# Four-stage conditional layer on eight cores: a mask laid over stored sums in parts 1 and 2, and the bias added in place in PSUM

**Profile.** One profiled execution on the slowest core, in us unless ns is written; L12 is line 12 of the kernel. 1 busy time (PEld: TensorE's weight loads), 2 busy tenths in 40 slices (PEclk: granted clock), 3 DMA queues, 4 the chain that ended last, 5 costly groups with the idle time before them and its releaser, 6 DMA issues.

```text
span 157.4 us, 2616 instructions; the slowest of 8 cores (156.6 to 157.4 us)
## 1 busy us (share of the span) xinstructions
PE 150.3 (95%) x830; PEld 129.4 (82%) x830; DVE 92.0 (58%) x134; ACT 73.4 (47%) x125; POOL 72.1 (46%) x64
## 2 busy tenths in 40 slices
PE   5889999999999999999999999999999999999991
PEld 4679999888888888888878888888887888888880
DVE  1789437845889938314269973151521284869881
ACT  3034793575417474039983430443423112696560
POOL 3683068648981978750089831333323040025302
PEclk9999999999999999999999999999999999999998
DMA  3949889993959994451006024010000000000113
GB/s 92 286 130 325 202 231 249 282 324 122 256 121 207 293 282 156 104 162 71 0 5 195 0 74 92 4 52 0 0 0 2 4 0 0 0 0 0 71 67 133
DMA packets 6860, 18.09 MB, mean 115 GB/s; under 512 B 1232, under 2 KB 1760, under 8 KB 6592
## 3 DMA queue, kind: packets, MB, share of 16 engines
q1 hardware_dynamic: 5008, 11.52, 25.4%
q0 software_dynamic: 1696, 6.37, 14.5%
q10 hardware_dynamic: 144, 0.04, 0.2%
HBM read 16.88 MB, written 1.05 MB: 114 GB/s over the span
## 4 chain that ended last, share of the span: by engine, by line
PE 74%; issue 6%; DMA 5%; ACT 4%; POOL 4%; DVE 3%; POOLq 1%; ACTq 0%; DVEq 0%
PE turn L928 43%; PE xp L928 21%; PE rank L928 8%; DMA w3raw<-w3t,idx 3%; DMA idt<-ids 2%; POOL w3raw L400 2%; POOL actr L417 2%; ACT w3h L605 2%; ACT bdh L493 1%; PE xp L1018 1%; PE turn L937 1%; DVE w0sel L698 1%; POOLq L101 1%; ACT actr L493 1%; DVE w0pick L350 1%
## 5 line engine op out<-in xcount | busy, mean ns | idle before, releaser
L928 PE MATMUL turn<-xth,wgh 128*128 128x512 f32 (+1 forms) x88 | 34.6, 393 | 0.0
L928 PE MATMUL turn<-xth,wgl 128*128 128x512 f32 (+1 forms) x88 | 34.5, 392 | 0.0
L928 PE MATMUL turn<-xtl,wgh 128*128 128x512 f32 (+1 forms) x88 | 34.3, 390 | 0.0
L417 POOL TENSOR_TENSOR actr<-actf,actr 128x512 fp32r<-128x512 f32 (+1 forms) x11 | 16.5, 1504 | 27.6 <-ACT actr L493 27.6
L928 PE MATMUL xp<-wdh,actr 128*128 128x512 f32 (+3 forms) x98 | 28.2, 371 | 0.4 <-POOL actr L417 0.4
L693 DVE TENSOR_TENSOR actf<-turn,sil 128x512 f32<-128x512 f32 (+1 forms) x11 | 7.6, 688 | 31.7 <-PE turn L928 30.1
L417 POOL TENSOR_TENSOR btl<-btraw,bth 128x512 fp32r<-128x512 f32 (+1 forms) x11 | 15.6, 1418 | 16.7 <-ACT bth L493 16.7
L675 DVE TENSOR_TENSOR wgl<-wgraw,wgh 128x1024 fp32r<-128x1024 f32 (+1 forms) x11 | 16.2, 1469 | 8.4 <-ACT wgh L493 8.2
L521 ACT ACTIVATE sil<-turn 128x512 f32<-128x512 f32 (+1 forms) x11 | 6.6, 596 | 29.8 <-PE turn L928 29.8
L928 PEld LDWEIGHTS xp<-wdh,actr 128*128 128x128 f32 (+1 forms) x98 | 17.3, 189 | 3.3 <-issue 0.5
L928 PEld LDWEIGHTS turn<-xtl,wgh 128*128 128x128 f32 (+1 forms) x88 | 16.3, 185 | 3.8
(11 more groups left out here) (155 smaller groups left out, 277.4 us busy)
## 6 DMA issues: line engine op xcount, KB each, us to landing
wgraw<-wgu_t SPq DMA_DIRECT2D x10, 512.0 KB
wdraw<-wd_t SPq DMA_DIRECT2D x10, 256.0 KB
xraw<-x SPq DMA_DIRECT2D x2, 512.0 KB, 6.0
out<-fo SPq DMA_DIRECT2D x3, 256.0 KB, 2.0
wgraw<-wgu_t SPq DMA_DIRECT2D x1, 384.0 KB
w0raw<-w0t SPq DMA_DIRECT2D x1, 272.0 KB, 3.5
b1raw<-b1t SPq DMA_DIRECT2D x1, 256.0 KB
a1raw<-a1t SPq DMA_DIRECT2D x1, 256.0 KB
```

The costliest lines, as they stand in the source:

```text
L417: nc.gpsimd.tensor_tensor(dst, src, f(high), ALU.subtract).then_inc(s, 1)
L928: return nc.tensor.matmul(dst, stat, mov, start=start, stop=stop, skip_group_check=True)
```

**Timings so far.**

| quantity | value |
| --- | --- |
| time, median of 3 runs (range) | 159.66 us (159.21 to 160.16) |
| profiled execution: its own time / its span | 159.05 us / 157.4 us |
| spans of the eight cores | 156.6 to 157.4 us |
| granted TensorE clock, mean of a core | 0.995 to 1.000 |
| TensorE matmuls busy | 150.3 us (95%) |
| VectorE / ScalarE / GpSimd busy | 92.0 / 73.4 / 72.1 us |

**Computes.**

```python
def _L3_cond_ref(x, session_ids, channel_counts, seq_lens, W_sess, b_sess, W2, b2):
    cmask = (jnp.arange(x.shape[1])[None, :] < channel_counts[:, None]).astype(x.dtype)
    xm = x * cmask[:, :, None]
    W = W_sess[session_ids]
    b = b_sess[session_ids]
    h = jnp.einsum('bct,bch->bht', xm, W) + b[:, :, None]
    h = jax.nn.gelu(h, approximate=False)
    out = jnp.einsum('bht,hs->bst', h, W2) + b2[None, :, None]
    tmask = (jnp.arange(x.shape[2])[None, :] < seq_lens[:, None]).astype(x.dtype)
    return out * tmask[:, None, :]

x = x + _L0_cond_ref(...)      # 32x32 weights, one of 16 per entry
x = x + _L1_cond_ref(...)      # rank 16 adapter, one of 8
x = x + _L2_cond_ref(...)      # gated MLP, 512 -> 1376 -> 512, with adapters; its result is x3
x = x + _L3_cond_ref(x, ...)   # out = x3 + mask * (W2 gelu(W_sess x3 + b_sess) + b2)
```

**Change tried.** Parts 1 and 2 take the way of parts 3 and 4: VectorE or ScalarE copies x3 into `fo` first, b2 is added to x3 in PSUM in place by a VectorE operation (`add_b2`, now for parts 1 to 4, in the place of the two matmuls with ones), layer 3's second matmul accumulates onto it, and the sum is laid over `fo` by predicate. GpSimd's residual for part 2 and VectorE's for part 1 go, and so do bias and mask as an operation of their own there; part 0 keeps both. The kept sums of part 4 are copied out and written back to PSUM by ScalarE, where before they were split in two halves and put back by two matmuls with the identity. The stores leave in the order 0, 1, 2, 3, 4 (before: 0, 1, 3, 2, 4). The loads and tables for the ones and the identity go.

```diff
@@ -148,8 +145,8 @@
         xth, xtl = sb("xth", [P, KH, NT], R32), sb("xtl", [P, KH, NT], R32)
         place = at(at_x)
         tmask = place("tmask", [P, G, T], F32)
-        kept_h, kept_l = place("kept_h", [P, T // 2], R32), place("kept_l", [P, T // 2], R32)
-        x3f = place("x3f", [P, G - 1, T], F32)
+        kept = place("kept", [P, T // 2], F32)
+        x3f = place("x3f", [P, T], F32)
 
         tm = sb("tm", [P, NT], F32)
         t1h, t1l = sb("t1h", [P, NT], R32), sb("t1l", [P, NT], R32)
@@ -223,10 +220,6 @@
             g, a, w = PARTS[n]
             return xp[:, 0, 0:w] if n == LATE else xp[:, g, a:a + w]
 
-        def x3_kept(n):
-
-            return x3f[:, n, :] if n < G - 1 else x3_sums(n)
-
         def steps_of(n):
             _, a, w = PARTS[n]
             return slice(a, a + w)
@@ -240,9 +233,7 @@
 
         def mlp_out(n):
 
-            if n < G - 1:
-                return hidden(n, 0)
-            return x3_sums(n)
+            return x3_sums(n) if n else hidden(0, 0)
 
         def second_low(n):
 
...
@@ -380,16 +371,17 @@
             load_wd(0)
             for dst, src in ((w2raw, w2t), (b2col, b2t)):
                 sp.dma_start(dst[:], src).then_inc(d_small, 16)
-            sp.dma_start(b2row[:], b2r).then_inc(d_b2r, 16)
             for c in range(1, FC):
                 if c + 1 < FC:
                     load_wgu(c + 1)
                 load_wd(c)
 
-            for n in (0, 1, 3, 2, LATE):
+            for n in range(LATE + 1):
                 g = PARTS[n][0]
-
-                sp.wait_ge(*{0: (s_f2, 1), 1: (s_f2_dve, 1), 2: (s_f2, 2)}.get(n, (s_f2_last, n - G + 2)))
+                if n == 0:
+                    sp.wait_ge(s_f2, 1)
+                else:
+                    sp.wait_ge(s_f2_last, n)
                 sp.dma_start(out[g * P:(g + 1) * P, steps_of(n)], fo[:, g, steps_of(n)]).then_inc(d_out[g % 2], 16)
             for i, done in enumerate(d_out):
                 sp.wait_ge(done, 16 * len([g for g, _, _ in PARTS if g % 2 == i]))
@@ -461,12 +453,6 @@
                                    allow_small_or_imprecise_dtypes=True).then_inc(s_steps, 1)
                     pool.wait_ge(s_w2h, 1)
                     low(w2l[:], w2raw[:], w2h[:], s_w2l)
-                    pool.wait_ge(s_b2h, 1)
-                    pool.wait_ge(s_w2l, 1)
-                    low(b2parts[CH:2 * CH], b2row[CH:2 * CH], b2parts[CH:2 * CH], s_b2l)
-                    pool.wait_ge(s_steps, 1)
-                    pool.wait_ge(s_b2l, 1)
-                    nc.gpsimd.tensor_scalar(ones[:], steps[:, 0:T // 2], 0.0, None, ALU.is_ge).then_inc(s_ones, 1)
 
             def gelu_low(n):
 
@@ -476,16 +462,14 @@
                     pool.wait_ge(s_o, before(n) + 1)
                 low(gl[:, g % 2, 1, t], graw[:, g % 2, 1, t], gh[:, g % 2, 1, t], second_low(n)[0])
 
-            def residual(n):
-
-                pool.wait_ge(s_f1, n + 1)
-                nc.gpsimd.tensor_tensor(fo[:, n, :], x3_kept(n), fo[:, n, :], ALU.add).then_inc(s_f2, 1)
+            def residual():
+
+                pool.wait_ge(s_f1, 1)
+                nc.gpsimd.tensor_tensor(fo[:, 0, :], x3f[:], fo[:, 0, :], ALU.add).then_inc(s_f2, 1)
 
             gelu_low(0)
             gelu_low(1)
-            residual(0)
-            pool.wait_ge(s_gl_dve, 2)
-            residual(2)
+            residual()
 
         @block.scalar
         def _(act):
@@ -589,14 +573,9 @@
                 if c + 1 < FC:
                     b_high(c + 1)
                 wd_high(c)
-                if c == 1:
-                    act.wait_ge(s_ident, 1)
-                    copy(identr[:], ident[:], s_identr)
                 if c == 2:
                     act.wait_ge(d_small, 32)
                     copy(w2h[:], w2raw[:], s_w2h)
-                    act.wait_ge(d_b2r, 16)
-                    copy(b2parts[:], b2row[:], s_b2h)
                 if c == B3_AT + 1:
                     act.wait_ge(d_w3, 16 * 2 * G)
                     act.wait_ge(s_btl, EARLY)
@@ -617,7 +596,7 @@
 
             act.wait_ge(s_up, FC)
             act.wait_ge(s_down, NOW)
-            copy(kept_h[:], xp[:, G - 1, steps_of(LATE)], s_kept_h)
+            copy(kept[:], xp[:, G - 1, steps_of(LATE)], s_kept)
             for odd in range(2):
                 act.wait_ge(s_tdm, odd + 1)
                 copy(tokens(td[side(odd)], odd), tokens(tm[side(odd)], odd), s_tdh)
@@ -649,6 +628,9 @@
                     act.wait_ge(s_o, before(n) + 1)
                 copy(gh[:, g % 2, 1, t], graw[:, g % 2, 1, t], s_gh[1])
 
+            def under(n):
+                copy(fo[:, PARTS[n][0], steps_of(n)], x3_sums(n), s_under)
+
             x3_high(0)
             x3_high(1)
             gelu(0)
@@ -656,11 +638,16 @@
             gelu(1)
             gelu_high(1)
             x3_high(2)
+            act.wait_ge(s_kept, 1)
+            act.wait_ge(s_x3f, 1)
+            copy(x3_sums(LATE), kept[:], s_moved)
             x3_high(3)
+            act.wait_ge(s_x3l, 6)
+            under(2)
             gelu(2)
             gelu_high(2)
-            act.wait_ge(s_x3l, 2 * G)
-            copy(fo[:, G - 1, steps_of(G - 1)], x3_sums(G - 1), s_under)
+            act.wait_ge(s_x3l, 8)
+            under(3)
             act.wait_ge(s_x3, LATE + 1)
             copy(x3whole[:], x3_sums(LATE), s_x3whole)
             gelu(3)
@@ -835,8 +822,6 @@
             dve.wait_ge(s_up, FC)
             for g in range(G):
                 nc.vector.tensor_scalar(tmask[:, g, :], steps[:], seqf[:, g:g + 1], None, ALU.is_lt).then_inc(s_tmask, 1)
-            dve.wait_ge(s_kept_h, 1)
-            low(kept_l[:], xp[:, G - 1, steps_of(LATE)], kept_h[:], s_kept)
             dve.wait_ge(s_down, FC)
             def td_mask(odd):
                 nc.vector.scalar_tensor_tensor(
@@ -855,7 +840,7 @@
 
             def x3_keep(n):
                 dve.wait_ge(s_x3, n + 1)
-                nc.vector.tensor_copy(x3_kept(n), x3_sums(n)).then_inc(s_x3f, 1)
+                nc.vector.tensor_copy(fo[:, 1, :] if n else x3f[:], x3_sums(n)).then_inc(s_x3f, 1)
 
             def x3_low(n):
                 g, t, src = PARTS[n][0], steps_of(n), x3_sums(n)
@@ -881,21 +866,30 @@
                     dve.wait_ge(s_gh[h], n + 1)
                     low(gl[:, g % 2, h, t], graw[:, g % 2, h, t], gh[:, g % 2, h, t], second_low(n)[0] if h else s_gl[0])
 
-            def bias_and_mask(n):
+            def bias_and_mask():
+                dve.wait_ge(d_small, 32)
+                dve.wait_ge(s_o, 1)
+                dve.wait_ge(s_tmask, 1)
+                nc.vector.scalar_tensor_tensor(out=fo[:, 0, :], in0=mlp_out(0), scalar=b2col[:, 0:1],
+                                               in1=tmask[:, 0, :], op0=ALU.add, op1=ALU.mult).then_inc(s_f1, 1)
+
+            def add_b2(n):
+                dve.wait_ge(d_small, 32)
+                if n == 1:
+                    dve.wait_ge(s_x3f, 2)
+                elif n < LATE:
+                    dve.wait_ge(s_under, n - 1)
+                else:
+                    dve.wait_ge(s_x3whole, 1)
+                nc.vector.tensor_scalar(x3_sums(n), x3_sums(n), b2col[:, 0:1], None, ALU.add).then_inc(s_with_b2, 1)
+
+            def lay_over(n):
+
                 g, t = PARTS[n][0], steps_of(n)
-                dve.wait_ge(s_o, n + 1)
-                dve.wait_ge(s_tmask, g + 1)
-                nc.vector.scalar_tensor_tensor(out=fo[:, g, t], in0=mlp_out(n), scalar=b2col[:, 0:1],
-                                               in1=tmask[:, g, t], op0=ALU.add, op1=ALU.mult).then_inc(s_f1, 1)
-
-            def residual(n):
-                dve.wait_ge(s_f1, n + 1)
-                nc.vector.tensor_tensor(fo[:, n, :], x3_kept(n), fo[:, n, :], ALU.add).then_inc(s_f2_dve, 1)
-
-            def lay_over(n):
-
-                g, t = PARTS[n][0], steps_of(n)
-                dve.wait_ge(s_under, n - G + 2)
+                if n == 1:
+                    dve.wait_ge(s_x3f, 2)
+                else:
+                    dve.wait_ge(s_under, n - 1)
                 dve.wait_ge(s_tmask, g + 1)
                 dve.wait_ge(s_o, n + 1)
                 nc.vector.copy_predicated(fo[:, g, t], tmask[:, g, t].bitcast(I32), x3_sums(n)).then_inc(s_f2_last, 1)
@@ -904,21 +898,23 @@
             x3_keep(0)
             x3_low(1)
             x3_keep(1)
+            add_b2(1)
             gelu_high(0)
             gelu_low(0)
             gelu_high(1)
             gelu_low(1)
             x3_low(2)
-            x3_keep(2)
-            bias_and_mask(0)
+            bias_and_mask()
             x3_low(3)
-            bias_and_mask(1)
+            add_b2(2)
+            lay_over(1)
             gelu_high(2)
             gelu_low(2, (0, 1))
-            residual(1)
+            add_b2(G - 1)
+            add_b2(LATE)
             gelu_high(3)
             gelu_low(3, (0, 1))
-            bias_and_mask(2)
+            lay_over(2)
             lay_over(3)
             lay_over(LATE)
 
@@ -1089,8 +1085,10 @@
```

(41 more changed lines are left out.)

**Estimate beforehand.** TensorE was taken to set the pace to about 153.9 us, then part 2's residual and store the end. Gains of 0.55 + 0.65 - 0.15 = about 1.05 us gave 158.6 us, range 157.8 to 159.7.

**Effect.** The kernel now needs 0.86% less time.

The changed kernel takes 158.41 us (median of 20 runs) where the kernel before takes 159.56 us (20 runs taken beside it). The ratio is 0.9914 with a 95% interval of 0.9887 to 0.9941: faster by 0.9%, some 1.4 us. The ratio goes by the fast runs alone (four of the 20 runs of the changed kernel were in the chip's slower state, two of them near 177 us), so it is not the quotient of the two medians. Seven cores of the profiled execution span 155.0 to 155.8 us (before: 156.6 to 157.4 us). Core 7 spans 157.5 us, and because of it alone the profiled execution took 159.04 us, as long as that of before (159.05). Its first sums wait for the load of x until 9.01 us (7.4 to 8.3 us on the others), its layer 3 starts some 2 us behind the others, and from there it is like them. Rows of after are therefore read on core 2, which was also the core shown of before.

A forecast was written before the change was run, and what follows sets the result against it.

The forecast's parts named there:

- the forecast 1.05 us: Whole kernel: 0.55 us at the last store plus 0.65 on TensorE less 0.15 for VectorE's additions, about 1.05 us gained.
- The end hung on part 2 and not on the part computed last: Kernel's end: part 2's GpSimd residual and store hold part 4's store until 155.1 us; 0.55 us gained without them.
- the new delay: Kernel's end: the last store can start some 0.1 us after part 4's copy.
- TensorE's gain of 0.65 us less 0.15: TensorE: up to 0.65 us from four matmuls and a wait that go, less 0.15 us for additions on VectorE.
- the four matmuls: TensorE: four 256-wide matmuls, two with the identity and two with ones, go at about 0.12 us each, 0.48 us.
- the wait for part 0's bias and mask: TensorE, before part 2's hidden matmul: the 0.19 us wait should go, as VectorE no longer copies part 2 ahead.
- VectorE's additions: VectorE, ahead of part 3's gelu split: two 256-column additions, about 0.45 us each, replace a 512-wide residual; 0.15 us lost.
- The way to the other side: ScalarE's copies and VectorE's additions stall TensorE by over 1.5 us, about 160.3 us; slower by over 0.5% given 0.11.

**Why the prediction was right, and where its sum was short.**

**The main cause.** Most of the gain lies behind TensorE. In the kernel before, part 4's data was ready while its store still stood in SyncE's queue behind part 2's, which waited for a GpSimd residual of 1.27 us. On core 2 that residual ended at 154.66 us, 0.22 us after part 4's data (154.44), and then part 2's store of 256 KB was issued directly ahead of the last one. Taking part 2 off that path brings 0.9 of the 1.5 us by which the end of the kernel moved (this and the moves below are medians of the cores, counted from ScalarE's first copy of x3): with part 2 alone put back into its old way, TensorE kept its earlier end and 0.91 us were lost; with part 2 alone changed in the kernel before, 1.11 us were gained (0.15 of it on TensorE). Most of the 0.9 us hangs on the place of part 2's store and less on the residual's length: in the changed kernel, with no residual of part 2 and nothing but its store held until just before part 4's, 0.68 us were lost. Whether a shorter residual alone, as VectorE's of 0.69 us for part 1, would have brought as much was not run. The other 0.5 us is TensorE's. The time went from 159.56 to 158.41 us, ratio 0.9914 (0.9887 to 0.9941), within the range of 157.8 to 159.7 us and near the 158.6 us forecast. That it came so near is in part chance, since the gain was larger than the forecast 1.05 us: 1.4 us by the ratio, and at the end of the span 0.53 + 0.69 + 0.27 = 1.49 us (TensorE, the way from part 4's data to its store, the landing).

**The end hung on part 2 and not on the part computed last: right.** The forecast read it from two rows: GpSimd's residual ends after part 4's predicated copy has, and the last store starts at 155.1 us though its data is there at 154.44. Between the data of part 4 and the end of its store's issue lay 1.09 us before and 0.40 us after, 0.69 us gained where 0.55 was forecast. The start of the store had been taken as 155.1, rounded down from 155.15, the new delay as 0.1 us where it is 0.07, and the issue itself took 0.33 us in place of 0.39.

**The landing of the last store: left out of the sum.** The forecast moved the last store's start and kept its landing as it was. From the end of the issue to the end of the span it fell from 1.99 to 1.72 us, 0.27 us that were not counted. Before, part 4's 128 KB moved at the end of one block with part 2's 256 KB. With nothing changed in the new kernel but part 2's store held until just before part 4's, the landing went back to 1.94 us and the kernel lost 0.68 us, 0.47 of it in the queue. The Trainium skill's page "DMA: Bandwidth & Descriptors", section "Queues, rings and completion order", says that each DMA engine consumes the descriptors of a ring in order; the traffic agrees, as part 4's bytes come behind part 2's in one block. The same page of the Trainium skill, section "Anatomy of one DMA — SWDGE (gpsimd) path", gives about 2.0 us of fixed cost and the bytes at 436 GB/s for a DMA issued from GpSimd, which would be some 2.3 us for 128 KB (an estimate by it). SyncE's last store took 1.72 + 0.33 = 2.05 us from the start of its issue to the end of the span behind finished stores, and 1.99 + 0.39 = 2.38 us directly behind part 2's, so no single figure holds for both.

**TensorE's gain of 0.65 us less 0.15: right in its net, not in its terms.** Net, TensorE's last matmuls begin 0.53 us sooner. The forecast had 0.48 us for the four matmuls and up to 0.19 for the wait for part 0's bias and mask, less 0.15 for VectorE's additions. The wait gives 0.15 us: so much sooner TensorE's last matmuls begin with part 2 alone changed in the kernel before. The four matmuls give 0.37 us, not 0.48, measured by putting them back: the first of the two matmuls with ones had stood in a gap in which TensorE waits for ScalarE's copy of part 4's x3 (`x3whole`), and 0.09 us of that gap is still there without it. The 0.15 us that VectorE's additions were to cost do not show on TensorE: on core 2 of the changed kernel the two additions, 0.88 us together, end at 149.72 us, as the gelu of part 3 does (149.74), and the two low halves of the split behind them are done by 150.83 us, while TensorE takes the first of them at 151.03 and the second at 151.39 without a gap before it. Two terms were thus too large, in opposite directions, and nearly cancel, which is luck and not a reading.

**The way to the other side did not come.** The forecast named as the strongest rival that the new chain of ScalarE's copies and VectorE's additions stalls TensorE by over 1.5 us. On core 2 the one wait that the rows of layer 3's end show on TensorE is the 0.09 us for the `x3whole` copy, and that copy stood in the kernel before as well.

**No gain was seen from the main loop.** With or without the loads, copies and GpSimd operations that the change takes out of it, the loop takes 107.1 us on the cores that run it fastest, in every kernel measured. Some cores of each kernel take up to 1.6 us longer; whether the work taken out makes that more frequent is not shown.

**What to carry to other kernels.**

Follow the end of a kernel back from its last store, not from its last matmul: a store can stand ready behind another one in the same queue, and then a slow operation ahead of that other store sets the end. Where stores leave one after the other, let them leave in the order in which their data can be ready with time between, and keep a large one from going out directly ahead of the last. When a matmul is taken off a busy TensorE, look at what the next matmul waits for, since part of the removed time may have covered that wait.

**What was not expected of the hardware.**

The landing of a store of 128 KB depends on the store just ahead of it: 1.72 to 1.73 us from the end of its issue to the end of the span in the three kernels in which the stores ahead had finished moving, 1.94 to 1.99 us in the three in which a store of 256 KB was issued directly ahead of it.

An addition of a column in place in PSUM by VectorE (`xp` to `xp`, 128x512) took 0.76 us, where a 128x512 copy from PSUM to SBUF took 0.69 us (both rows of the changed kernel, core 2). The two differ in the operation as well as in where they write, so the 0.07 us between them is not the price of PSUM alone. The row of 128x256 additions shows 0.88 us for two.

```profile
137.18 0.69 DVE L843 COPY fo<-xp 128x512 f32<-128x512 f32 x1
137.98 0.76 DVE L884 TENSOR_SCALAR xp<-xp,b2col 128x512 f32<-128x512 f32 x1
```
